# A three-step gated graph network in float32r pairs on one core: operand addresses, the order of the first loads, and the order of the first adjacency product

## Chip, cores and metric

One core of a Trainium2 chip runs the whole kernel. The metric is the device time of one execution in microseconds (us), lower is better. The kernel before takes 951.02 us (median of 3 runs, 950.61 to 951.09).

## What is computed

A batch of 16 graphs, each with 512 nodes of 256 features, goes through three gated steps with one adjacency matrix; then the input is added and each row is normalised. The in-matrix and the out-matrix are the same here, so the two halves of each `(256, 512)` weight are added first and multiplied once.

```python
for _ in range(3):
    a_in  = einsum('nm,bmd->bnd', adj, h)
    a_out = einsum('nm,bmd->bnd', adj, h)
    av = concatenate([a_in, a_out], -1)
    z  = sigmoid(lin(av, w3) + lin(h, u3))
    r  = sigmoid(lin(av, w4) + lin(h, u3))
    hv = tanh(lin(av, w5) + lin(r * h, u5))
    h  = (1 - z) * h + z * hv
out = layernorm(x + h)
```

## The kernel before

**Numbers as pairs.** Every operand of TensorE (PE) is held as two float32r tensors, `..._hi` (the rounded value) and `..._lo` (what the rounding left). A product is three matmuls into one PSUM bank, hi by hi (L428), weight hi by moving lo (L429), weight lo by moving hi (L430); lo by lo is left out. Each matmul has a 128x128 stationary operand and a 128x512 moving one.

**Units.** The 16 graphs are taken two at a time (8 pairs, two slots, even units work on slot 0, odd ones on slot 1). A pair has six units k = 0 to 5 (3 steps by 2 slots), 48 units in all. In a unit PE multiplies, in this order: u3 by the state `hT` of the slot (12 matmuls), w4 by `aT` (12), w3 by `aT` (12), w5 by `aT` (12), u5 by `rh` (12), and then the adjacency for the next unit, the rows `nat` of the other slot as the stationary operand and `adjT` as the moving one (24). That is 84 matmuls a unit; the last unit has no adjacency, and one adjacency stands ahead of the first unit, so there are 4,032. ScalarE (ACT) and VectorE (DVE) copy, split, apply the functions and update `h` meanwhile. The order on each engine is written out by hand; engines meet by semaphores only.

**Addresses.** The first 16,512 bytes of a partition are reserved, and `to_row` (L117) fills up to 18,432 = 9 x 2,048. Tensors follow one another as they are declared (L118 to L171). By their sizes, in bytes past a multiple of 2,048, the operands of PE start at:

| operand | offset |
|---|---|
| `adjT`, the weights `u3T`, `w4T`, `u5T`, `nat` and `hT` of slot 0, `aT` | 0 |
| `nat` of slot 1 and `rh` (behind `ident`, 512 bytes) | 512 |
| `w5T` (behind `small`, 128 bytes) | 640 |
| `w3T` (behind `moment_space`, 128 bytes) | 768 |
| `hT` of slot 1 (behind `stats`, 2 x 96 bytes) | 960 |

The hi and the lo of a tensor have the same offset.

**The start.** SyncE (SP) issues the loads one after the other (L313 to L319): the left half of the adjacency, the first graph `x_in[0]`, the right half, the five weights in the order u3, w4, w3, w5, u5, then `x_in[1]` and `x_mixed[1]`. PE transposes the four column tiles of the adjacency (`prepare`, L464) and between them the graph (L477). ACT casts each out of its bank to `adjT_hi` (L581), DVE subtracts for `adjT_lo` (L684, `prepare_low`). Then comes the first adjacency (L482), in which half j = 0 takes for each of the four row tiles t the three products of a pair, and half j = 1 after it. Behind it PE transposes the five weights (L484 to L492) and begins unit 0. DVE adds the weight halves in its own order (`add_weight_halves`, L689), w4, w3 and w5, before it makes `u3T_lo`, and later it transposes `x_mixed[1]` (L662) ahead of its work of unit 0.

**The end.** The last graph is transposed back by PE (L530), summed, normalised and stored in halves (L366).

Of the kernel before, what the change touches and what calls it, by code (L numbers as in the profile page):

```python
# [52 lines left out]
def gated_graph_steps_kernel(nc: bass.Bass, x, adj, w3_w, w3_b, u3_w, u3_b, w4_w, w4_b,  # L53
                             w5_w, w5_b, u5_w, u5_b, out):
    F32 = mybir.dt.float32
    F32R = mybir.dt.float32r
# [3 lines left out]
    P = 128  # L60
    B, N, D = x.shape
    STEPS = 3
    SLOTS = 2
    PAIRS = B // SLOTS
    UNITS = STEPS * SLOTS
    NT = N // P
    DT = D // P
    HALVES = 2
# [9 lines left out]
    def half(p, k, j):  # L78
        return 2 * UNITS * p + (2 * k + j + 1)
# [21 lines left out]
    with ctx:  # L101
        def sb(name, shape, dt=F32):
            return ctx.enter_context(nc.sbuf_tensor(name, shape, dt))

        def sem(name):
            return ctx.enter_context(nc.semaphore(name))


        WEIGHTS = ("u3", "w4", "w3", "w5", "u5")
        BIASES = ("w3", "w4", "w5", "u3", "u5")  # L110
# [3 lines left out]
        def pair_of(name, shape, dt):  # L114
            return [sb(f"{name}{s}", shape, dt) for s in range(SLOTS)]

        sb("to_row", [P, (-RESERVED % ROW) // 4])  # L117
        adjT_hi = sb("adjT_hi", [P, NT, N], F32R)  # L118
        adjT_lo = sb("adjT_lo", [P, NT, N], F32R)
        wT_hi, wT_lo = {}, {}  # L120
        for w in ("u3", "w4", "u5"):
            wT_hi[w] = sb(f"{w}T_hi", [P, DT, D], F32R)
            wT_lo[w] = sb(f"{w}T_lo", [P, DT, D], F32R)
        nat_hi = [sb("nat_hi0", [P, NT * D], F32R)]
        nat_lo = [sb("nat_lo0", [P, NT * D], F32R)]
        hT_hi = [sb("hT_hi0", [P, DT, N], F32R)]
        hT_lo = [sb("hT_lo0", [P, DT, N], F32R)]
        aT_hi = sb("aT_hi", [P, DT, N], F32R)
        aT_lo = sb("aT_lo", [P, DT, N], F32R)

        ident = sb("ident", [P, P])
        nat_hi.append(sb("nat_hi1", [P, NT * D], F32R))
        nat_lo.append(sb("nat_lo1", [P, NT * D], F32R))
        rh_hi = sb("rh_hi", [P, DT, N], F32R)
        rh_lo = sb("rh_lo", [P, DT, N], F32R)

        small = sb("small", [P, 32])
        bias_in = small[:, 0:10].rearrange("p (b t) -> p b t", t=DT)
        bias = small[:, 10:16].rearrange("p (g t) -> p g t", t=DT)
        minus_half = small[:, 16:20]  # L140
        minus_mean = small[:, 20:24]
        wT_hi["w5"] = sb("w5T_hi", [P, DT, D], F32R)
        wT_lo["w5"] = sb("w5T_lo", [P, DT, D], F32R)

        moment_space = sb("moment_space", [P, 32])
        moments = [moment_space[:, 8 * s:8 * s + 8].rearrange("p (t m) -> p t m", m=2) for s in range(SLOTS)]
        var_eps = [moment_space[:, 16 + 4 * s:20 + 4 * s] for s in range(SLOTS)]
        rstd = [moment_space[:, 24 + 4 * s:28 + 4 * s] for s in range(SLOTS)]
        wT_hi["w3"] = sb("w3T_hi", [P, DT, D], F32R)
        wT_lo["w3"] = sb("w3T_lo", [P, DT, D], F32R)  # L150

        stats = [sb(f"stats{s}", [P, NT, 6]) for s in range(SLOTS)]
        hT_hi.append(sb("hT_hi1", [P, DT, N], F32R))
        hT_lo.append(sb("hT_lo1", [P, DT, N], F32R))

        x_in = pair_of("x_in", [P, NT, D], F32)
        x_mixed = pair_of("x_mixed", [P, NT, D], F32)
# [30 lines left out]

        u_bank, ra_bank, z_bank, v_bank = banks[0:2], banks[2:4], banks[4:6], banks[6:8]
        PREP = [("adj", 0, 4), ("adj", 1, 5), ("adj", 2, 6), ("adj", 3, 7),  # L190
                ("u3", 0, 4), ("w4", 0, 5), ("w3", 0, 6), ("w5", 0, 7), ("u5", 0, 2)]
        SPLIT = {what: q + 1 for q, (what, i, bank) in enumerate(PREP)}


        x_loaded = [sem(f"x_loaded{s}") for s in range(SLOTS)]
# [15 lines left out]
        a_done = sem("a_done")  # L211
        last_transposed = sem("last_transposed")

        prep_hi = sem("prep_hi")
        u_copied = sem("u_copied")
        r_ready = sem("r_ready")
# [6 lines left out]
        nat_hi_ready = sem("nat_hi_ready")  # L223
# [4 lines left out]
        prep_lo = sem("prep_lo")  # L228
# [11 lines left out]
        nat_lo_ready = sem("nat_lo_ready")  # L240
        a_lo_ready = sem("a_lo_ready")
# [47 lines left out]
        def _(sp):  # L289
# [23 lines left out]
            sp.dma_start(adj_in[:, :, 0:columns], adj_rows[:, :, 0:columns]).then_inc(adj_loaded[0], 16)  # L313
            sp.dma_start(x_in[0][:, :, :], x_rows[0]).then_inc(x_loaded[0], 16)
            sp.dma_start(adj_in[:, :, columns:N], adj_rows[:, :, columns:N]).then_inc(adj_loaded[1], 16)
            for w, src in (("u3", u3_w), ("w4", w4_w), ("w3", w3_w), ("w5", w5_w), ("u5", u5_w)):
                sp.dma_start(w_in[w][:, :, :], src.rearrange("(t p) i -> p t i", p=P)).then_inc(w_loaded[w], 16)
            sp.dma_start(x_in[1][:, :, :], x_rows[1]).then_inc(x_loaded[1], 16)
# [106 lines left out]
        def _(pe):  # L425
# [11 lines left out]
                                   first and d == 0, last and d == DT - 1)  # L437
                return done

            def adjacency(p, k, j, first=False):  # L440

                s = k % SLOTS
                if not first:
                    pe.wait_ge(r_ready, half(p, k - 1, j))
                for t in range(NT):
                    if j == 0 and first and t % (NT // HALVES) == 0:
                        pe.wait_ge(nat_lo_ready, half(p, k, t // (NT // HALVES)))
                    elif j == 0 and t == 0:
                        pe.wait_ge(nat_lo_ready, half(p, k, 1))
                    if j == 0 and first:  # L450
                        pe.wait_ge(prep_lo, t + 1)
                    hi, lo = (n[s][:, t * D + j * P:t * D + (j + 1) * P] for n in (nat_hi, nat_lo))
                    done = product(ra_bank[j], hi, lo, adjT_hi[:, t, :], adjT_lo[:, t, :], t == 0, t == NT - 1)
                done.then_inc(a_done, 1)
# [16 lines left out]
            for q in range(NT):  # L471
                if q == NT // HALVES:

                    pe.wait_ge(x_loaded[0], 16)
                    for j in range(HALVES):
                        for t in range(NT):
                            done = nc.tensor.transpose(u_bank[j][:, t * P:(t + 1) * P],  # L477
                                                       x_in[0][:, t, j * P:(j + 1) * P], ident[:, :])
                        done.then_inc(x_transposed, 1)
                pe.wait_ge(adj_loaded[q // (NT // HALVES)], 16)  # L480
                prepare(q)
            for j in range(HALVES):  # L482
                adjacency(0, 0, j, first=True)
            for q in range(NT, len(PREP)):  # L484
                w = PREP[q][0]
                if w in w_sum:
                    pe.wait_ge(w_added, 1 + list(w_sum).index(w))
                else:
                    pe.wait_ge(w_loaded[w], 16)
                if w == PREP[-1][0]:  # L490
                    pe.wait_ge(a_lo_ready, half(0, 0, 0))
                prepare(q)  # L492
            pe.wait_ge(prep_lo, SPLIT["u3"])

            def pair(p, last):
                for k in range(UNITS):
                    s = k % SLOTS


                    pe.wait_ge(h_lo_ready, half(p, k, 1))  # L500
                    for j in range(HALVES):
                        weigh(u_bank[j], "u3", j, hT_hi[s], hT_lo[s]).then_inc(u_done, 1)

                    pe.wait_ge(a_lo_ready, half(p, k, 1))
                    if k == 0:
                        pe.wait_ge(prep_lo, len(PREP))
                    for j in range(HALVES):
                        weigh(ra_bank[j], "w4", j, aT_hi, aT_lo).then_inc(r_done, 1)

                    if k > 0:  # L510
                        pe.wait_ge(z_ready, half(p, k - 1, 1))
                    for j in range(HALVES):
                        weigh(z_bank[j], "w3", j, aT_hi, aT_lo).then_inc(z_done, 1)

                    if k > 0:
                        pe.wait_ge(v_ready, half(p, k - 1, 1))
                    for j in range(HALVES):
                        weigh(v_bank[j], "w5", j, aT_hi, aT_lo, last=False)
                    pe.wait_ge(rh_lo_ready, half(p, k, 1))
                    for j in range(HALVES):  # L520
                        weigh(v_bank[j], "u5", j, rh_hi, rh_lo, first=False).then_inc(v_done, 1)
                    if k < UNITS - 1 or not last:
                        for j in range(HALVES):
                            adjacency(p, k + 1, j)
                if last:

                    for j in range(HALVES):
                        pe.wait_ge(h_ready, half(p, UNITS - 1, j))
                        for t in range(NT):
                            done = nc.tensor.transpose(u_bank[j][:, t * P:(t + 1) * P],  # L530
                                                       hT[1][:, j, t * P:(t + 1) * P], ident[:, :])
                        done.then_inc(last_transposed, 1)
                else:

                    pe.wait_ge(z_ready, half(p, UNITS - 1, 1))
                    pe.wait_ge(v_ready, half(p, UNITS - 1, 1))

            with pe.Fori(0, PAIRS - 1) as p:
                pair(p, False)
            pair(PAIRS - 1, True)  # L540

        @block.scalar
# [386 lines left out]
```

## Time and profile before

| | |
|---|---|
| median of 3 runs | 951.02 us (950.61 to 951.09) |
| the profiled execution | 950.59 us, of which 948.8 us span from the first to the last instruction |
| granted TensorE clock, mean over the span | 0.994 |
| PE busy | 932.7 us, 98% of the span, 4098 matmuls and transposes |
| DVE busy | 814.4 us, 86% |
| ACT busy | 471.6 us, 50% |
| chain of work that ended last | PE 97% |

A matmul's busy time is longer than its step, since one begins before the end of the one before it. So the steps are read from the start times in the timeline: the start of a group's first matmul, subtracted from the start of the next group's first one, is the time of all matmuls in between.

### The profile page before, as it was taken

To read this page: it belongs to the slowest core of one execution; us is meant where nothing else is said; L and a number is where in the kernel's file an instruction comes from. 1 tells how busy PE (TensorE), PEld (TensorE's weight loads), DVE (VectorE), ACT (ScalarE), POOL (GpSimd) and SP (SyncE) were. 2 spreads that over 40 slices of the span, in tenths; PEclk is the share of its full clock that TensorE was granted. 3 is DMA by queue.
4 is the path that set the end of the run, shared out by engine and by line. 5 is a ranking of instruction groups with operands and counts; after the bars stand their busy time and mean duration, and the time that the engine had idled before them with its cause. 6 is when DMAs were issued, how large, how long until landed. Compare 5 with 4: busy or idle time off the path is not lost.

```text
span 948.8 us, 11675 instructions
## 1 busy us (share of the span) xinstructions
PE 932.7 (98%) x4098; PEld 765.8 (81%) x4098; DVE 814.4 (86%) x1366; ACT 471.6 (50%) x794; POOL 31.0 (3%) x37
## 2 busy tenths in 40 slices
PE   8999999999999999999999999999999999999994
PEld 7888888888888888888888888888888888888883
DVE  6878799888998889978898888988889888898877
ACT  5544555455544554455445554555445544554443
POOL 1000000000000000000000000000000000000005
PEclk9999999999999999999999999999999999999997
DMA  6321232223222322233223412243113321231111
GB/s 201 88 67 45 56 78 88 67 68 81 50 88 66 98 57 44 88 86 91 44 44 98 120 47 44 46 129 91 44 44 82 117 66 44 64 92 45 45 35 55
DMA packets 67360, 68.90 MB, mean 73 GB/s; under 512 B 5264, under 2 KB 62608, under 8 KB 67344
## 3 DMA queue, kind: packets, MB, share of 16 engines
q1 hardware_dynamic: 67184, 68.70, 26.8%
q8 instruction: 8, 0.13, 0.0%
q14 instruction: 8, 0.07, 0.0%
q0 software_dynamic: 160, 0.01, 0.0%
HBM read 19.40 MB, written 8.39 MB: 29 GB/s over the span
## 4 chain that ended last, share of the span: by engine, by line
PE 97%; POOL 1%; DMA 1%; issue 1%; DVE 1%; ACT 0%; POOLq 0%; SPq 0%; DVEq 0%
PE bank L428 32%; PE bank L430 32%; PE bank L429 32%; DMA adj_in<-in_adj_dram 1%; PE bank L464 0%; POOL hT L419 0%; POOL x_mixed L416 0%; DVE rh_lo L870 0%; POOL moment_space L404 0%; DVE y L842 0%; POOLq L101 0%; DVE bank L862 0%; ACT r_sb L610 0%; ACT z_sb L622 0%; DVE rh L866 0%
## 5 line engine op out<-in xcount | busy, mean ns | idle before, releaser
L562 ACT CAST aT_hi<-bank 128x512 fp32r<-128x512 f32 x96 | 56.6, 589 | 198.8 <-PE bank L430 198.8
L428 PE MATMUL bank<-adjT_hi,nat_hi 128*128 128x512 f32 x384 | 149.5, 389 | 0.0
L430 PE MATMUL bank<-adjT_hi,nat_lo 128*128 128x512 f32 x384 | 149.4, 389 | 0.0
L429 PE MATMUL bank<-adjT_lo,nat_hi 128*128 128x512 f32 x384 | 149.4, 389 | 0.0
L862 DVE TENSOR_TENSOR bank<-bank,u_sb 128x512 f32<-128x512 f32 x96 | 66.7, 699 | 84.6 <-PE bank L430 82.4
L590 ACT ACTIVATE v_sb<-bank,small 128x512 f32<-128x512 f32 x96 | 66.3, 690 | 85.4 <-PE bank L430 85.4
L743 DVE STREAM_TRANSPOSE h_blocks<-hT 128x512 f32<-128x512 f32 x94 | 101.9, 1084 | 0.0
L610 ACT ACTIVATE r_sb<-bank,small 128x512 f32<-128x512 f32 x96 | 65.7, 689 | 56.6 <-DVE bank L862 56.6
L597 ACT COPY u_sb<-bank 128x512 f32<-128x512 f32 x96 | 56.3, 587 | 73.8 <-PE bank L430 73.8
L428 PEld LDWEIGHTS bank<-adjT_hi,nat_hi 128*128 128x128 f32 x384 | 72.1, 188 | 15.0
L430 PEld LDWEIGHTS bank<-adjT_hi,nat_lo 128*128 128x128 f32 x384 | 72.1, 188 | 15.0
L429 PEld LDWEIGHTS bank<-adjT_lo,nat_hi 128*128 128x128 f32 x384 | 72.1, 188 | 14.9
L622 ACT ACTIVATE z_sb<-bank,small 128x512 f32<-128x512 f32 x96 | 61.9, 689 | 33.3 <-DVE bank L874 33.3
L726 DVE TENSOR_TENSOR change<-v_sb,hT 128x512 f32<-128x512 f32 x94 | 64.4, 685 | 13.9 <-ACT v_sb L590 13.9
L428 PE MATMUL bank<-aT_hi,w5T_hi 128*128 128x512 f32 x192 | 76.1, 396 | 0.0
L429 PE MATMUL bank<-aT_lo,w5T_hi 128*128 128x512 f32 x192 | 75.9, 395 | 0.0
L428 PE MATMUL bank<-rh_hi,u5T_hi 128*128 128x512 f32 x192 | 75.7, 394 | 0.0
L430 PE MATMUL bank<-aT_hi,w5T_lo 128*128 128x512 f32 x192 | 75.7, 394 | 0.0
L428 PE MATMUL bank<-hT_hi,u3T_hi 128*128 128x512 f32 x192 | 75.3, 392 | 0.0
L430 PE MATMUL bank<-hT_hi,u3T_lo 128*128 128x512 f32 x192 | 75.2, 392 | 0.0
L429 PE MATMUL bank<-hT_lo,u3T_hi 128*128 128x512 f32 x192 | 75.2, 392 | 0.0
L430 PE MATMUL bank<-rh_hi,u5T_lo 128*128 128x512 f32 x192 | 75.2, 391 | 0.0
(99 smaller groups left out, 1928.5 us busy)
## 6 DMA issues: line engine op xcount, KB each, us to landing
nat<-h_blocks SPq DMA_DIRECT2D x188, 128.0 KB, 2.6
x_in<-in_x_dram SPq DMA_DIRECT2D x16, 512.0 KB, 4.1
x_res<-x_in SPq DMA_DIRECT2D x16, 512.0 KB, 3.8
x_mixed<-in_x_dram SPq DMA_DIRECT2D x15, 512.0 KB, 3.7
hT<-x_blocks SPq DMA_DIRECT2D x60, 128.0 KB, 2.7
out_dram<-y SPq DMA_DIRECT2D x15, 512.0 KB, 4.9
adj_in<-in_adj_dram SPq DMA_DIRECT2D x2, 512.0 KB, 5.2
change<-in_L_gnn_u_w_dram SPq DMA_DIRECT2D x2, 256.0 KB, 7.8
```

Source lines behind the costliest of these rows:

```text
L428: nc.tensor.matmul(bank[:, :], w_hi, m_hi, start=first, stop=False)
L429: nc.tensor.matmul(bank[:, :], w_hi, m_lo, start=False, stop=False)
L430: return nc.tensor.matmul(bank[:, :], w_lo, m_hi, start=False, stop=last)
L562: nc.scalar.copy(aT_hi[:, j, :], ra_bank[j][:, :]).then_inc(a_hi_ready, 1)
L590: nc.scalar.activation(v_sb[:, j, :], v_bank[j][:, :], ACT.Tanh, bias=bias[:, 2, j:j + 1]).then_inc(v_ready, 1)
L597: nc.scalar.copy(u_sb[:, j, :], u_bank[j][:, :]).then_inc(u_copied, 1)
L610: nc.scalar.activation(r_sb[:, j, :], ra_bank[j][:, :], ACT.Sigmoid, bias=bias[:, 1, j:j + 1]).then_inc(r_ready, 1)
L622: nc.scalar.activation(z_sb[:, j, :], z_bank[j][:, :], ACT.Sigmoid, bias=bias[:, 0, j:j + 1]).then_inc(z_ready, 1)
L726: nc.vector.tensor_tensor(change[:, j, :], v_sb[:, j, :], hT[s][:, j, :], ALU.subtract).then_inc(diff_ready, 1)
L743: nc.vector.transpose(h_blocks[s][:, :].rearrange("p (b t d i) -> p d b t i", b=QUADS, t=NT, d=DT)[:, j], hT[s][:, j, :].rearrange("p (t j ...
L862: nc.vector.tensor_tensor(ra_bank[j][:, :], ra_bank[j][:, :], u_sb[:, j, :], ALU.add).then_inc(r_summed, 1)
```

## The change

All operands of PE are declared first, so that each starts at a multiple of 2,048 bytes; `ident` and what was packed into `small`, `moment_space` and `stats` become single tensors behind them. SP waits for the first graph to land before it issues the weights. The first adjacency takes the hi-by-hi products of both halves first, waiting for `adjT_hi` and `nat_hi` only, and then the other two products, half by half. The transposes of u5 go to bank 4 in place of bank 2, and so wait until DVE has read u3 out of bank 4 (`u3T_lo`) in place of waiting for `aT_lo`; the wait for `u3T_lo` behind them falls away. The w4 products of unit 0 wait for `w4T_lo` alone, and the wait for all weights moves to its w3 products.

```diff
-        wT_hi, wT_lo = {}, {}
-        for w in ("u3", "w4", "u5"):
-            wT_hi[w] = sb(f"{w}T_hi", [P, DT, D], F32R)
-            wT_lo[w] = sb(f"{w}T_lo", [P, DT, D], F32R)
-        nat_hi = [sb("nat_hi0", [P, NT * D], F32R)]
...
+        wT_hi = {w: sb(f"{w}T_hi", [P, DT, D], F32R) for w in WEIGHTS}
+        wT_lo = {w: sb(f"{w}T_lo", [P, DT, D], F32R) for w in WEIGHTS}
+        nat_hi = pair_of("nat_hi", [P, NT * D], F32R)
+        nat_lo = pair_of("nat_lo", [P, NT * D], F32R)
+        hT_hi = pair_of("hT_hi", [P, DT, N], F32R)
+        hT_lo = pair_of("hT_lo", [P, DT, N], F32R)
         aT_hi = sb("aT_hi", [P, DT, N], F32R)
         aT_lo = sb("aT_lo", [P, DT, N], F32R)
...
         rh_hi = sb("rh_hi", [P, DT, N], F32R)
         rh_lo = sb("rh_lo", [P, DT, N], F32R)
...
+        ident = sb("ident", [P, P])
+        bias_in = sb("bias_in", [P, len(BIASES), DT])
...
-                ("u3", 0, 4), ("w4", 0, 5), ("w3", 0, 6), ("w5", 0, 7), ("u5", 0, 2)]
+                ("u3", 0, 4), ("w4", 0, 5), ("w3", 0, 6), ("w5", 0, 7), ("u5", 0, 4)]
...
             sp.dma_start(adj_in[:, :, columns:N], adj_rows[:, :, columns:N]).then_inc(adj_loaded[1], 16)
+            sp.wait_ge(x_loaded[0], 16)
             for w, src in (("u3", u3_w), ("w4", w4_w), ("w3", w3_w), ("w5", w5_w), ("u5", u5_w)):
...
+            def first_adjacency():
+
+                def rows(n, t, j):
+                    return n[0][:, t * D + j * P:t * D + (j + 1) * P]
+
+                for j in range(HALVES):
+                    for t in range(NT):
+                        if j == 0:
+                            pe.wait_ge(prep_hi, t + 1)
+                            pe.wait_ge(nat_hi_ready, half(0, 0, t // (NT // HALVES)))
+                        nc.tensor.matmul(ra_bank[j][:, :], rows(nat_hi, t, j), adjT_hi[:, t, :],
+                                         start=t == 0, stop=False)
+                for j in range(HALVES):
+                    for t in range(NT):
+                        if j == 0:
+                            pe.wait_ge(prep_lo, t + 1)
+                            pe.wait_ge(nat_lo_ready, half(0, 0, t // (NT // HALVES)))
+                        nc.tensor.matmul(ra_bank[j][:, :], rows(nat_hi, t, j), adjT_lo[:, t, :],
+                                         start=False, stop=False)
+                        done = nc.tensor.matmul(ra_bank[j][:, :], rows(nat_lo, t, j), adjT_hi[:, t, :],
+                                                start=False, stop=t == NT - 1)
+                    done.then_inc(a_done, 1)
...
-            for j in range(HALVES):
-                adjacency(0, 0, j, first=True)
+            first_adjacency()
...
                 if w == PREP[-1][0]:
-                    pe.wait_ge(a_lo_ready, half(0, 0, 0))
+                    pe.wait_ge(prep_lo, SPLIT["u3"])
                 prepare(q)
-            pe.wait_ge(prep_lo, SPLIT["u3"])
...
                     if k == 0:
-                        pe.wait_ge(prep_lo, len(PREP))
+                        pe.wait_ge(prep_lo, SPLIT["w4"])
...
                     if k > 0:
                         pe.wait_ge(z_ready, half(p, k - 1, 1))
+                    else:
+                        pe.wait_ge(prep_lo, len(PREP))
```

## Rows read from the trace of the kernel before

**Rows 1.** The page: busy time of PE, and the chain that ended last.
```profile
PE 932.7 (98%) x4098; PEld 765.8 (81%) x4098; DVE 814.4 (86%) x1366; ACT 471.6 (50%) x794; POOL 31.0 (3%) x37
...
PE 97%; POOL 1%; DMA 1%; issue 1%; DVE 1%; ACT 0%; POOLq 0%; SPq 0%; DVEq 0%
```
**Rows 2.** Waits of PE, the longest of four (us in total, times, longest).
```profile
PE bank L530 <- DVE hT L783: 5.3, 2, 3.8
```
**Rows 3.** Timeline of PE (start us, us of one): units 0 to 2, the last unit.
```profile
16.91 0.49 PE L428 MATMUL bank<-hT_hi,u3T_hi 128*128 128x512 f32 x1
...
36.36 0.39 PE L428 MATMUL bank<-hT_hi,u3T_hi 128*128 128x512 f32 x1
...
41.90 0.39 PE L428 MATMUL bank<-aT_hi,w3T_hi 128*128 128x512 f32 x1
...
44.62 0.40 PE L428 MATMUL bank<-aT_hi,w5T_hi 128*128 128x512 f32 x1
...
50.17 0.39 PE L428 MATMUL bank<-adjT_hi,nat_hi 128*128 128x512 f32 x1
...
55.61 0.39 PE L428 MATMUL bank<-hT_hi,u3T_hi 128*128 128x512 f32 x1
...
61.05 0.39 PE L428 MATMUL bank<-aT_hi,w3T_hi 128*128 128x512 f32 x1
...
63.77 0.40 PE L428 MATMUL bank<-aT_hi,w5T_hi 128*128 128x512 f32 x1
...
69.32 0.39 PE L428 MATMUL bank<-adjT_hi,nat_hi 128*128 128x512 f32 x1
...
74.76 0.39 PE L428 MATMUL bank<-hT_hi,u3T_hi 128*128 128x512 f32 x1
...
927.97 0.40 PE L428 MATMUL bank<-aT_hi,w5T_hi 128*128 128x512 f32 x1
...
933.29 0.39 PE L430 MATMUL bank<-rh_hi,u5T_lo 128*128 128x512 f32 x1
```
**Rows 4.** Timeline of the first 20 us: PE, ACT and DVE ahead of unit 0.
```profile
4.87 1.07 PE L464 MATMUL bank<-ident,adj_in 128*128 128x128 f32 x8
...
6.29 1.09 PE L477 MATMUL bank<-ident,x_in 128*128 128x128 f32 x8 [0.35 <-DMA x_in<-in_x_dram]
...
8.27 1.09 PE L464 MATMUL bank<-ident,adj_in 128*128 128x128 f32 x8 [0.89 <-DMA adj_in<-in_adj_dram]
...
8.96 1.07 ACT L581 CAST adjT_hi<-bank 128x512 fp32r<-128x512 f32 x2 [1.30 <-PE bank L464]
9.11 0.48 PE L428 MATMUL bank<-adjT_hi,nat_hi 128*128 128x512 f32 x1
...
14.97 0.69 DVE L689 TENSOR_TENSOR u_sb<-z_sb 128x512 f32<-128x512 f32 x1
...
15.99 0.69 DVE L684 TENSOR_TENSOR u3T_lo<-bank,u3T_hi 128x512 fp32r<-128x512 f32 x1 [0.34 <-ACT u3T_hi L581]
...
16.43 0.60 PE L464 MATMUL bank<-ident,change 128*128 128x128 f32 x4
...
19.80 2.14 DVE L662 STREAM_TRANSPOSE x_blocks<-x_mixed 128x512 f32<-128x512 f32 x2
```
**Rows 5.** Timeline of SP's queue at the start: the loads that it issues.
```profile
0.76 0.45 SPq L313 DMA_DIRECT2D adj_in<-in_adj_dram  x1
...
2.35 0.51 SPq L317 DMA_DIRECT2D change<-in_L_gnn_u_w_dram  x1
...
4.21 0.47 SPq L317 DMA_DIRECT2D z_sb<-in_L_gnn_w_w_dram  x1
...
6.17 2.26 SPq L319 DMA_DIRECT2D x_mixed<-in_x_dram  x1
```
**Rows 6.** DMA issues of the first 30 us (KB each, us from issue to landing).
```profile
z_sb<-in_L_gnn_w_w_dram SPq DMA_DIRECT2D x1, 512.0 KB, 8.8
x_mixed<-in_x_dram SPq DMA_DIRECT2D x1, 512.0 KB, 11.2
```

More of the change, by code:

```diff
@@ L119, in gated_graph_steps_kernel @@
         adjT_lo = sb("adjT_lo", [P, NT, N], F32R)
-        wT_hi, wT_lo = {}, {}
-        for w in ("u3", "w4", "u5"):
-            wT_hi[w] = sb(f"{w}T_hi", [P, DT, D], F32R)
-            wT_lo[w] = sb(f"{w}T_lo", [P, DT, D], F32R)
-        nat_hi = [sb("nat_hi0", [P, NT * D], F32R)]
-        nat_lo = [sb("nat_lo0", [P, NT * D], F32R)]
-        hT_hi = [sb("hT_hi0", [P, DT, N], F32R)]
-        hT_lo = [sb("hT_lo0", [P, DT, N], F32R)]
+        wT_hi = {w: sb(f"{w}T_hi", [P, DT, D], F32R) for w in WEIGHTS}
@@ L128, in gated_graph_steps_kernel @@
+        wT_lo = {w: sb(f"{w}T_lo", [P, DT, D], F32R) for w in WEIGHTS}
[3 more added lines that the diff above has]
+        hT_lo = pair_of("hT_lo", [P, DT, N], F32R)
         aT_hi = sb("aT_hi", [P, DT, N], F32R)
         aT_lo = sb("aT_lo", [P, DT, N], F32R)
-        ident = sb("ident", [P, P])
-        nat_hi.append(sb("nat_hi1", [P, NT * D], F32R))
-        nat_lo.append(sb("nat_lo1", [P, NT * D], F32R))
@@ L134, in gated_graph_steps_kernel @@
         rh_hi = sb("rh_hi", [P, DT, N], F32R)
         rh_lo = sb("rh_lo", [P, DT, N], F32R)
[L137 to L153, printed above, removed]
@@ L154, in gated_graph_steps_kernel @@
-        hT_lo.append(sb("hT_lo1", [P, DT, N], F32R))
+        ident = sb("ident", [P, P])
+        bias_in = sb("bias_in", [P, len(BIASES), DT])
+        bias = sb("bias", [P, 3, DT])
+        minus_half = sb("minus_half", [P, NT])
+        minus_mean = sb("minus_mean", [P, NT])
+        moments = pair_of("moments", [P, NT, 2], F32)
+        var_eps = pair_of("var_eps", [P, NT], F32)
+        rstd = pair_of("rstd", [P, NT], F32)
+        stats = pair_of("stats", [P, NT, 6], F32)
         x_in = pair_of("x_in", [P, NT, D], F32)
@@ L438, in weigh, with adjacency @@
                 return done
-            def adjacency(p, k, j, first=False):
+            def first_adjacency():
[18 more added lines that the diff above has]
+                    done.then_inc(a_done, 1)
+            def adjacency(p, k, j):
                 s = k % SLOTS
-                if not first:
-                    pe.wait_ge(r_ready, half(p, k - 1, j))
+                pe.wait_ge(r_ready, half(p, k - 1, j))
                 for t in range(NT):
-                    if j == 0 and first and t % (NT // HALVES) == 0:
-                        pe.wait_ge(nat_lo_ready, half(p, k, t // (NT // HALVES)))
-                    elif j == 0 and t == 0:
+                    if j == 0 and t == 0:
                         pe.wait_ge(nat_lo_ready, half(p, k, 1))
-                    if j == 0 and first:
-                        pe.wait_ge(prep_lo, t + 1)
                     hi, lo = (n[s][:, t * D + j * P:t * D + (j + 1) * P] for n in (nat_hi, nat_lo))
```

## The prediction

> **What bounds the kernel now.** I read the page first. PE is busy for 98% of the span, and 97% of the chain that ended last is PE [rows 1]; so no other engine, and no load, sets the time between start and end. Next the waits of PE: only four, all in the first 9 us and the last 12, the largest 5.3 us in two pieces at the very end, on DVE [rows 2]. From the first matmul of unit 0 at 16.91 us to the last one at 933.29 us PE waits for nobody [rows 3]. What can be won there must come out of the matmuls' own step.
>
> So the third view is the timeline of PE, read as start times. The reader is to see that equal work doesn't take equal time [rows 3]. Three blocks of 24 matmuls:
>
> - adjacency: 50.17 to 55.61 and 69.32 to 74.76, 5.44 us both times, 226.7 ns a step.
> - u3 and w4: 36.36 to 41.90 in unit 1 (slot 1), 5.54 us; 55.61 to 61.05 in unit 2 (slot 0), 5.44 us.
> - w5 and u5: 44.62 to 50.17 and 63.77 to 69.32, 5.55 us in both slots. In the last unit, with quite other work on DVE and POOL around it, 23 steps from 927.97 to 933.29 are 5.32 us, 231.3 ns each: the same.
>
> A loss that repeats to 0.01 us whatever the neighbours do isn't a wait for an engine. It goes with the operands. The blocks at 226.7 ns hold all groups whose two operands start at offset 0 (u3 on slot 0, w4, the adjacency on `nat` of slot 0), and also `nat` of slot 1 at 512; w3 alone, 12 steps from 41.90 to 44.62 in 2.72 us, runs at 226.7 too, with `w3T` at 768. The slow blocks are those that hold `hT` of slot 1 (960), `w5T` (640) and `rh` (512). So "off the row" is not the rule, as 512 and 768 can be free; but every slow block has an operand off the row, and none that lies wholly on it is slow.
>
> **Part 1, the addresses.** After the change all groups are of the kind that is at 226.7 ns now. Saved: the w5 and u5 block 0.11 us in each of 48 units, 5.3 us; the u3 and w4 block 0.10 us in 24 odd units, 2.4 us; together 7.7. The same from the whole: 933.29 less 16.91 is 916.38 us for 4,007 steps; at 5.44/24 they would take 908.26; 8.1 us too much. Of these unit 0, 16.91 to 36.36 or 19.45 us, has 0.30 more than unit 2 with its 19.15 (55.61 to 74.76), which is a matter of the start and not of addresses; 7.8 are left. I take **7.8 us**, with 7.4 to 8.1 as its bounds for the reading of the rows. It lies wholly on the path, since PE waits for nothing beside it.
>
> Do the other engines keep up? A unit becomes 0.11 or 0.21 us shorter in 19.2, and DVE, the next one, is at 86% [rows 1]; 86% becomes 87%. Zero.
>
> The Trainium skill's page "SBUF — State Buffer" (section "Specifications (TRN2)") says that SBUF has lines of 16 bytes and that only crossing to a new line costs. All five offsets are multiples of 16, so by that page this part would give nothing and the sum would be the start alone; the block at 5.55 us beside the one at 5.44 doesn't agree with it.
>
> **Part 2, the weights behind x and adj.** The five weights, and all that is later in SP's queue (`x_in[1]`, `x_mixed[1]`, the moves of x), now stand behind a wait for the first graph. That graph has landed by 6.29 us, when PE transposes it [rows 4]; the first weight is issued then in place of 2.35 us [rows 5], so all issues come 3.95 us later. What is needed when: w5 lands at 4.21 + 8.8 = 13.0 us [rows 5, 6], and DVE adds it at 14.97 in its order, just ahead of `u3T_lo`, on which unit 0 hangs [rows 4]. Bounds of the new landing: 13.0, if the loads still run one behind the other without a gap, and 16.95, if the shift goes through whole, which would hold DVE and so PE up by 2.0 us. Between them: the first load of 512 KB took 4.1 us from its issue at 0.76 to its use at 4.87, the next one 1.42 more [rows 4, 5]; u3 by 6.3 + 4.1 = 10.4, and w4, w3, w5 at 1.42 each give 14.7 at the latest. I take **0**; the cover is 0.3 us. `x_mixed[1]` would be 3.5 steps further at 18 to 18.5, now 6.17 + 11.2 = 17.4, and DVE wants it at 19.80 [rows 4 to 6]: covered.
>
> The gain would be an earlier right half of adj, for which PE waits 0.89 us [rows 4]. It comes 8.27 less 6.29 = 1.98 us behind the graph, and the graph 1.42 behind the left half: with no weights beside it, it could come up to 0.56 earlier, or not at all if the loads run strictly in order. I take the middle, **-0.3**.
>
> **Part 3, hi by hi first.** There is no wait on a lo here to remove. But the fourth matmul now needs the fourth `adjT_hi`, the second of two casts that end at 8.96 + 1.07 = 10.03, and it is due three steps behind 9.11, at 9.79 [rows 4]; before, it was the tenth that needed it. **+0.2**, and everything behind it, the casts and `u3T_lo` too, moves along.
>
> **Part 4, u5 by way of bank 4.** Its transposes start at 16.43 now; they will wait for `u3T_lo`, 15.99 + 0.69 = 16.68 [rows 4]: **+0.25**. The split wait of w4 in unit 0 gives back part of the 0.30 that unit 0 has too much: **-0.1**, bounds 0 and -0.3.
>
> **The sum.** -7.8 + 0 - 0.3 + 0.2 + 0.25 - 0.1 = -7.75. The profiled execution, 950.59 us (948.8 span and 1.8 around it), becomes 942.8; its median stands 0.43 higher, so 951.02 becomes **943.3 us**. A difference under 0.2%, 1.9 us, can't be told from none.
>
> **Rivals.**
>
> *A, half of it (11%).* Only one of the two kinds of loss goes with the address, the other with something that stays, such as the pairing of tensors. If only w5 and u5 gain, -5.3: 945.7; if only slot 1 of u3, -2.4: 948.6. For it: 512 and 768 cost nothing, so the offset alone is no complete rule. Against: each group after the change has a twin on the row that is free of loss.
>
> *B, nothing (5%).* The slow step belongs to w5, u5 and slot 1 for another reason than where they start. Then the start alone counts, 951.02 plus 0.05: 951.1. For it speaks `rh` at 512, slow beside `nat` at 512, which isn't. Against: unit 1 and unit 2 differ in u3 by slot alone, and the slots by address alone. The skill's rule of 16-byte lines, above, would come to this.
>
> *C, slower (4%).* With all on the row, the weights being loaded and the operand being streamed start at the same place of a row in every matmul, and get in each other's way: place, the stream of PE; price, if all 4,032 steps took the 231.3 ns of w5 and u5 in place of 228.7 on the average now (916.38/4,007), 10.5 us: 961. It decides from a mean step over 228.7 ns on. Against it: u3 on slot 0, w4 and the adjacency on slot 0 have both operands on the row and are the fastest there are.
>
> *D, the whole gain, but late weights (5%).* The shift of 3.95 goes through, 2.0 us of wait: 945.3.
>
> **How the numbers follow.** The forecast gets 75%, its own range 942.3 (8.1 saved, adj early by 0.56, 0.2 more from the split wait) to 944.5 (7.4 saved, adj not early, nothing from the split wait, half a microsecond of lateness); A 11, B 5, C 4, D 5. To hold 8 in 10 with room I take 942.0 to 946.2, which takes in D and the larger half of A. Faster by over 1.9 us: the forecast, D and A, 91%; same: B, 5%; slower: C, 4%.
>
> **What would show it.** In the timeline of the changed kernel the 24 matmuls of w5 and u5 and, in odd units, of u3 and w4 should take 5.44 us; a unit 19.04. PE should still wait for nothing between unit 0 and the end. At the start: the wait for the right half of adj, a gap ahead of the fourth adjacency matmul, and u5's transposes behind `u3T_lo`. I'd be wrong if any block stays at 5.5, if the blocks on the row rise above 5.44, or if PE waits at the weights for longer than 1 us.

## The result, and the profile after

The changed kernel takes 943.49 us (median of 4 runs, 942.67 to 943.94) beside 950.82 for the one before (4 runs, 950.34 to 951.09): ratio 0.9923, 95% interval 0.9905 to 0.994. The forecast was 943.3. The profiled execution is 943.05 us with a span of 941.3.

The page's line of busy times, to hold beside [rows 1]: the engines do what they did.

```profile
PE 926.1 (98%) x4098; PEld 767.0 (81%) x4098; DVE 814.2 (86%) x1366; ACT 471.5 (50%) x794; POOL 30.8 (3%) x37
```

The waits of PE, three in all, beside [rows 2]. The two for loads are gone; one of 0.2 us for `u3T_lo` is new; between unit 0 and the end there is still none.

```profile
PE bank L534 <- DVE hT L787: 5.4, 2, 3.9
...
PE bank L468 <- DVE u3T_lo L688: 0.2, 1, 0.2
```

The timeline of PE in unit 1 and its last matmul, beside [rows 3]:

```profile
36.44 0.39 PE L414 MATMUL bank<-hT_hi,u3T_hi 128*128 128x512 f32 x1
...
41.88 0.39 PE L414 MATMUL bank<-aT_hi,w3T_hi 128*128 128x512 f32 x1
...
44.60 0.39 PE L414 MATMUL bank<-aT_hi,w5T_hi 128*128 128x512 f32 x1
...
50.04 0.39 PE L414 MATMUL bank<-adjT_hi,nat_hi 128*128 128x512 f32 x1
...
55.48 0.39 PE L414 MATMUL bank<-hT_hi,u3T_hi 128*128 128x512 f32 x1
...
925.65 0.39 PE L416 MATMUL bank<-rh_hi,u5T_lo 128*128 128x512 f32 x1
```

Every block of 24 is 5.44 us now: u3 and w4 on slot 1 (36.44 to 41.88), w5 and u5 (44.60 to 50.04), the adjacency (50.04 to 55.48); the unit is 19.04.

The start, beside [rows 4]:

```profile
5.00 1.92 PE L468 MATMUL bank<-ident,adj_in 128*128 128x128 f32 x8
...
6.71 1.53 PE L481 MATMUL bank<-ident,x_in 128*128 128x128 f32 x8
...
8.08 1.04 PE L468 MATMUL bank<-ident,adj_in 128*128 128x128 f32 x8
...
8.87 2.42 PE L436 MATMUL bank<-adjT_hi,nat_hi 128*128 128x512 f32 x8
...
14.78 0.60 PE L468 MATMUL bank<-ident,change 128*128 128x128 f32 x4
...
16.92 0.63 PE L468 MATMUL bank<-ident,change 128*128 128x128 f32 x4 [0.23 <-DVE u3T_lo L688]
...
17.30 0.48 PE L414 MATMUL bank<-hT_hi,u3T_hi 128*128 128x512 f32 x1
```

The whole account: unit 0 starts at 17.30 in place of 16.91, +0.39. From there to the last matmul it is 908.35 us (925.65 less 17.30) in place of 916.38, -8.03. Behind that 15.65 in place of 15.5, +0.15. Together -7.5, which is 948.8 less 941.3.

Of these only the middle one is far from the spread. Unit 0 starts anywhere from 16.30 to 18.09 us in the traces below, and kernels with the order of before start it at 16.91, 17.54 and 16.76 (before, the first and the third run). So a start is read here from stretches that repeat over the traces, and not from where unit 0 begins in one.

### The profile page after: what moved, and what is told of

Read it like the earlier page. It is cut to its first block, busy times and chain, and to the rows that moved or that the text cites. A ratio compares the mean times of both kernels' runs of the same rounds, so it can differ in the third digit from the quotient of the medians.

```text
span 941.3 us, 11681 instructions
## 1 busy us (share of the span) xinstructions
PE 926.1 (98%) x4098; PEld 767.0 (81%) x4098; DVE 814.2 (86%) x1366; ACT 471.5 (50%) x794; POOL 30.8 (3%) x37
## 4 chain that ended last, share of the span: by engine, by line
PE 97%; POOL 1%; issue 1%; DVE 1%; ACT 0%; POOLq 0%; DVEq 0%
PE bank L414 32%; PE bank L416 32%; PE bank L415 32%; PE bank L474 0%; PE bank L468 0%; POOL hT L405 0%; POOL x_mixed L402 0%; DVE rh_lo L874 0%; PE bank L436 0%; PE bank L445 0%; PE bank L443 0%; POOL rstd L390 0%; PE bank L481 0%; DVE y L846 0%; POOLq L101 0%
## 5 line engine op out<-in xcount | busy, mean ns | idle before, releaser
L414 PE MATMUL bank<-adjT_hi,nat_hi 128*128 128x512 f32 x376 | 146.3, 389 | 0.0
L594 ACT ACTIVATE v_sb<-bank,bias 128x512 f32<-128x512 f32 x96 | 66.2, 690 | 80.1 <-PE bank L416 80.1
L614 ACT ACTIVATE r_sb<-bank,bias 128x512 f32<-128x512 f32 x96 | 65.6, 689 | 56.2 <-DVE bank L866 56.2
L416 PEld LDWEIGHTS bank<-adjT_hi,nat_lo 128*128 128x128 f32 x376 | 70.6, 188 | 14.7
L415 PEld LDWEIGHTS bank<-adjT_lo,nat_hi 128*128 128x128 f32 x376 | 70.6, 188 | 14.7
L626 ACT ACTIVATE z_sb<-bank,bias 128x512 f32<-128x512 f32 x96 | 61.8, 690 | 33.3 <-DVE bank L878 33.3
L414 PE MATMUL bank<-aT_hi,w4T_hi 128*128 128x512 f32 x192 | 74.7, 389 | 0.0
L415 PE MATMUL bank<-aT_lo,w4T_hi 128*128 128x512 f32 x192 | 74.7, 389 | 0.0
L416 PE MATMUL bank<-aT_hi,w4T_lo 128*128 128x512 f32 x192 | 74.7, 389 | 0.0
L414 PE MATMUL bank<-aT_hi,w3T_hi 128*128 128x512 f32 x192 | 74.7, 389 | 0.0
L415 PE MATMUL bank<-aT_lo,w3T_hi 128*128 128x512 f32 x192 | 74.7, 389 | 0.0
L416 PE MATMUL bank<-aT_hi,w3T_lo 128*128 128x512 f32 x192 | 74.7, 389 | 0.0
```

Of the source, the lines that this page charges most:

```text
L414: nc.tensor.matmul(bank[:, :], w_hi, m_hi, start=first, stop=False)
L415: nc.tensor.matmul(bank[:, :], w_hi, m_lo, start=False, stop=False)
L416: return nc.tensor.matmul(bank[:, :], w_lo, m_hi, start=False, stop=last)
L594: nc.scalar.activation(v_sb[:, j, :], v_bank[j][:, :], ACT.Tanh, bias=bias[:, 2, j:j + 1]).then_inc(v_ready, 1)
L614: nc.scalar.activation(r_sb[:, j, :], ra_bank[j][:, :], ACT.Sigmoid, bias=bias[:, 1, j:j + 1]).then_inc(r_ready, 1)
L626: nc.scalar.activation(z_sb[:, j, :], z_bank[j][:, :], ACT.Sigmoid, bias=bias[:, 0, j:j + 1]).then_inc(z_ready, 1)
```

## Experiments

Beside each expectation stands what was measured; block times are read as above. Kernels 4 to 6 and 8 to 11 ran once; there the block times carry the reading, which repeat to 0.01 us from unit 1 on, and not the total. From the fourth experiment on, the seventh apart, the operands of PE are placed by a small helper that reads a table of offsets past a multiple of 2,048 (0 where none is named), and the diff is that table.

**1. The addresses alone.**

```diff
 # the kernel before, with the declarations of the changed one
+        wT_hi = {w: sb(f"{w}T_hi", [P, DT, D], F32R) for w in WEIGHTS}
...
-        wT_hi["w5"] = sb("w5T_hi", [P, DT, D], F32R)
...
```

> The kernel before with the addresses of the changed one, and nothing else of the change. Theory (the whole gain is the operands' addresses): blocks of 24 matmuls at 5.44 us everywhere, unit 0 still starting near 16.9 us, total 7.5 to 8.1 us under the kernel before, about 943. Rival (the order of the loads and of the first adjacency gives part of it): less than 7 us of gain, the rest in the other kernel.

943.66 us beside 950.66, ratio 0.9925 (0.9909 to 0.9942). All blocks at 5.44. The first matmul of unit 0 and the last of the last unit:

```profile
17.54 0.49 PE L413 MATMUL bank<-hT_hi,u3T_hi 128*128 128x512 f32 x1
...
926.09 0.39 PE L415 MATMUL bank<-rh_hi,u5T_lo 128*128 128x512 f32 x1
```

908.55 us lie between them, 7.83 less than the 916.38 before. The gain is that of the whole change; the rival falls. A miss beside it: unit 0 starts at 17.54 and not near 16.9, though the order at the start is that of before.

**2. The order alone.**

```diff
 # the changed kernel, with the declarations of the one before
-        wT_hi = {w: sb(f"{w}T_hi", [P, DT, D], F32R) for w in WEIGHTS}
...
+        wT_hi["w5"] = sb("w5T_hi", [P, DT, D], F32R)
...
```

> The changed kernel with the addresses of the one before: weights behind the first graph, hi by hi first, u5 by way of bank 4. Theory: the blocks with w5 and with hT of slot 1 are back at 5.55 and 5.54 us, unit 0 starts 0 to 0.5 us later than in the kernel before, total within 1 us of it. Rival: the order is worth something, total 1 to 3 us under the kernel before.

951.02 us, ratio 1.0003 (0.9993 to 1.0013): no difference. The slow blocks are back, w5 and u5 from 44.67 to 50.22, and unit 0 starts at 17.15. From there to the last matmul it is 916.19 us, as before.

**3. Is it the row of 2,048?**

```diff
+        sb("to_256", [P, 32])
         wT_hi["w5"] = sb("w5T_hi", [P, DT, D], F32R)
...
+        sb("to_256_b", [P, 32])
         wT_hi["w3"] = sb("w3T_hi", [P, DT, D], F32R)
...
+        sb("to_256_c", [P, 16])
         hT_hi.append(sb("hT_hi1", [P, DT, N], F32R))
```

> The kernel before with three paddings, so that w5T starts at 768, w3T at 1024 and hT of slot 1 at 1280 bytes past a row, nat of slot 1 and rh still at 512: no operand is moved onto a row. Theory (a multiple of 256 is enough, as 512 and 768 cost nothing before): all blocks at 5.44 us, total 7.5 to 8.1 us under the kernel before. Rival (only the row is free, and 512 in rh costs too): w5 and u5 stay at 5.48 us or more, the gain is under 6 us.

942.70 us, ratio 0.9916 (0.9899 to 0.9932), all blocks at 5.44. The row isn't needed: 320 bytes of padding give what the new layout gives, with five tensors left off the row. The total is 0.96 us under that of the first run, but unit 0 starts 0.78 us earlier (16.76); from there to the last matmul both take the same, 908.56 and 908.55.

**4. Can the loss be moved?**

```diff
+        OFFSET = {'w3T': 640, 'hT0': 960}
```

> The changed kernel with two operands moved off the row: w3T to 640 and hT of slot 0 to 960; w5T and hT of slot 1 stay on it. Theory (the start address makes the loss, whichever tensor has it): u3 and w4 take 5.54 us in the units of slot 0, which never lost any, and 5.44 in those of slot 1; the loss of the w5 block moves ahead to w3, 2.80 us for its 12, and runs out in w5; total 7 to 8 us over the changed kernel, about 951. Rival (w5, u5 and slot 1 lose for a reason of their own, or the pairing of tensors counts): the losses don't appear at w3 and slot 0, total within 2 us of the changed kernel.

950.35 us. The timeline of PE, slot 1 and then slot 0:

```profile
36.30 0.39 PE L426 MATMUL bank<-hT_hi,u3T_hi 128*128 128x512 f32 x1
...
41.75 0.40 PE L426 MATMUL bank<-aT_hi,w3T_hi 128*128 128x512 f32 x1
...
55.45 0.39 PE L426 MATMUL bank<-hT_hi,u3T_hi 128*128 128x512 f32 x1
...
61.00 0.40 PE L426 MATMUL bank<-aT_hi,w3T_hi 128*128 128x512 f32 x1
63.80 0.40 PE L426 MATMUL bank<-aT_hi,w5T_hi 128*128 128x512 f32 x1
```

u3 and w4 take 5.55 us on slot 0 and 5.45 on slot 1, the reverse of before, and w3, never slow till now, takes 2.80 for its 12. The loss follows the address, not the tensor.

**5 and 6. Which offsets?** First stationary operands, then moving ones.

```diff
 # the fifth
+        OFFSET = {'u3T': 64, 'w5T': 128, 'nat0': 192, 'nat1': 320}
 # the sixth
+        OFFSET = {'hT0': 64, 'hT1': 128, 'rh': 192, 'aT': 256}
```

> The changed kernel with four stationary operands moved off the row, by different amounts: u3T to 64, w5T to 128, nat of slot 0 to 192, nat of slot 1 to 320; all moving operands stay on the row. Theory (a stationary operand is free only at a multiple of 256): all four groups step at 233 ns, with a tail into the group behind; u3 costs about 0.10 us a unit, w5 0.11, the adjacency 0.16 to 0.19, together 17 to 19 us, total 960 to 963. Rival (64 or 128 is already enough for some of them, 640 was bad for another reason): one or more of the four stay at 226.7 ns, total under 958.

> The changed kernel with the moving operands moved off the row: hT of slot 0 to 64, of slot 1 to 128, rh to 192, aT to 256; all stationary ones stay on it. Theory (a multiple of 256 is free, others not): u3 steps at 233 ns in both slots and u5 too, each with a tail; w4, w3 and w5 stay at 226.7 but for tails; 0.10 us a unit each, total 9 to 10 us over the changed kernel, about 953. Rival 1 (128 is enough for a moving operand): slot 1 stays at 226.7, total about 950.5. Rival 2 (256 isn't enough for a moving operand): w4, w3 and w5 are slow as well, total over 960.

958.4 and 951.49 us, both under what I expected. The fifth, the adjacency with `nat` of slot 0 and of slot 1:

```profile
50.48 0.39 PE L426 MATMUL bank<-adjT_hi,nat_hi 128*128 128x512 f32 x1
...
55.98 0.40 PE L426 MATMUL bank<-hT_hi,u3T_hi 128*128 128x512 f32 x1
...
69.80 0.40 PE L426 MATMUL bank<-adjT_hi,nat_hi 128*128 128x512 f32 x1
...
75.40 0.40 PE L426 MATMUL bank<-hT_hi,u3T_hi 128*128 128x512 f32 x1
```

The sixth, w3 with w5, then u5, then u3 on slot 0:

```profile
41.58 0.39 PE L426 MATMUL bank<-aT_hi,w3T_hi 128*128 128x512 f32 x1
...
47.02 0.39 PE L426 MATMUL bank<-rh_hi,u5T_hi 128*128 128x512 f32 x1
49.82 0.39 PE L426 MATMUL bank<-adjT_hi,nat_hi 128*128 128x512 f32 x1
55.28 0.40 PE L426 MATMUL bank<-hT_hi,u3T_hi 128*128 128x512 f32 x1
58.04 0.40 PE L426 MATMUL bank<-aT_hi,w4T_hi 128*128 128x512 f32 x1
```

`aT` at 256 is free (5.44), `hT` of slot 1 at 128 is not (2.79 us, 36.05 to 38.84), so both rivals of the sixth fall. All offsets that are no multiple of 256 cost, but not the same: `nat` at 192 steps at 5.50/24 = 229 ns, at 320 at 5.60/24 = 233; `rh` at 192 steps at 2.80/12 = 233, `hT` at 64 at 2.76/12 = 230. So 192 is the cheap one for weights and a dear one for a stream, and 64 the other way round. That is what a distance would do, weights less stream, modulo 256: 192 for both cheap ones, 64 for both dear ones. In the fifth, `nat` at 192 is why the total is under the forecast.

**7. The wait of the weights alone.**

```diff
 # the first kernel of these, with one line more
             sp.dma_start(adj_in[:, :, columns:N], adj_rows[:, :, columns:N]).then_inc(adj_loaded[1], 16)
+            sp.wait_ge(x_loaded[0], 16)
```

> The addresses of the changed kernel and the wait of the weights for the first graph, but the first adjacency, the bank of u5 and the waits as before. Theory (the wait brings the right half of adj early by 0.2 to 0.7 us, the two other edits of the start only cost, 0.3 for hi by hi and 0.2 for the bank): unit 0 starts at 16.2 to 16.9 us, ahead of the 17.30 of the changed kernel, total 0.3 to 1 us under it, 942.4 to 943.4, which the runs alone can hardly tell. Rival (hi by hi first or bank 4 hides some lateness of the weights): unit 0 starts later than 17.3.

942.41 us (median of 5), ratio 0.9912 (0.9899 to 0.9926), the lowest of all, though no more below the changed kernel than the runs' own spread. The start:

```profile
7.39 1.09 PE L450 MATMUL bank<-ident,adj_in 128*128 128x128 f32 x8 [0.54 <-DMA adj_in<-in_adj_dram]
...
8.24 0.48 PE L414 MATMUL bank<-adjT_hi,nat_hi 128*128 128x512 f32 x1
...
13.83 0.60 PE L450 MATMUL bank<-ident,change 128*128 128x128 f32 x4
...
14.71 0.69 DVE L675 TENSOR_TENSOR u_sb<-z_sb 128x512 f32<-128x512 f32 x1 [0.53 <-DMA z_sb<-in_L_gnn_w_w_dram]
...
16.30 0.48 PE L414 MATMUL bank<-hT_hi,u3T_hi 128*128 128x512 f32 x1
```

The right half of adj is there 0.88 us earlier than before (7.39 beside 8.27), unit 0 starts at 16.30. The first adjacency takes 5.59 us, as it did before (9.11 to 14.69), beside 5.91 in the changed kernel (8.87 to 14.78). Since starts vary, all traces together: the right half, issued at 1.8 us, lands 5.5 to 6.1 us later in the ten with the wait and 6.3 to 7.0 in the three without it (before, 1, 3); the first adjacency takes 5.57 to 5.60 us in the four that have its order of before (before, 1, 3, 7) and 5.86 to 5.98 in the nine with hi by hi first. Both effects repeat. The 1.00 us by which unit 0 starts ahead of the changed kernel is not all theirs; about half of it goes with a clock that rose earlier (below, part 2).

**8. All at 960.**

```diff
+        OFFSET = {'adjT': 960, 'aT': 960, 'rh': 960, 'nat0': 960, 'nat1': 960, 'hT0': 960, 'hT1': 960, 'u3T': 960, 'w4T': 960, 'w3T': 960, 'w5T': 960, 'u5T': 960}
```

> The changed kernel with every operand of PE at 960 bytes past a row. Theory A (the loss of the weight load and that of the stream overlap): steps near 233 ns everywhere, 27 us over the changed kernel, 970. Theory B (the two losses add up): steps near 240 ns, 50 us over it, 993 or more.

943.75 us: no loss at all, and both theories fall, with all that I held so far. None of these operands is at a multiple of 256.

```profile
50.72 0.39 PE L426 MATMUL bank<-adjT_hi,nat_hi 128*128 128x512 f32 x1
...
56.16 0.39 PE L426 MATMUL bank<-hT_hi,u3T_hi 128*128 128x512 f32 x1
```

5.44 us for the adjacency, and the same for every block of 24. What the two operands of each matmul have in common is the distance 0. (The start shows something else: DVE waits 0.76 us for w5, and unit 0 starts at 17.97.)

**9. Each pair at one offset.**

```diff
+        OFFSET = {'u3T': 64, 'hT0': 64, 'hT1': 64, 'w4T': 128, 'w3T': 128, 'w5T': 128, 'aT': 128, 'u5T': 192, 'rh': 192}
```

> The changed kernel with each pair of operands at one offset, but another one for each group: u3T and hT at 64, w4T, w3T, w5T and aT at 128, u5T and rh at 192, nat and adjT on the row. The theory that a start must be a multiple of 256 fell with the kernel that has all at 960 and loses nothing. New theory (what counts is the distance between the start of the weights and that of the stream, modulo 256): steps of 226.7 ns in every group but for a few at the seams, total 942 to 945. Rival 1 (960 is a good place, 64, 128 and 192 are bad ones): u3, w4, w3, w5 and u5 at 229 to 233 ns, total 955 to 965. Rival 2 (all operands of the program must share one offset): losses in every group.

949.89 us, a miss in size. Unit 2:

```profile
55.21 0.39 PE L426 MATMUL bank<-hT_hi,u3T_hi 128*128 128x512 f32 x1
...
57.97 0.39 PE L426 MATMUL bank<-aT_hi,w4T_hi 128*128 128x512 f32 x1
...
60.73 0.39 PE L426 MATMUL bank<-aT_hi,w3T_hi 128*128 128x512 f32 x1
...
66.17 0.39 PE L426 MATMUL bank<-rh_hi,u5T_hi 128*128 128x512 f32 x1
68.94 0.39 PE L426 MATMUL bank<-adjT_hi,nat_hi 128*128 128x512 f32 x1
74.42 0.39 PE L426 MATMUL bank<-hT_hi,u3T_hi 128*128 128x512 f32 x1
```

w3 and w5, with both operands at 128, take 5.44 together: equal offsets are free wherever they lie, and rivals 1 and 2 fall. But the first group behind each change of the common offset takes 0.04 us more (u3, w4 and u5 2.76 to 2.77, the adjacency 5.48), whether it has 12 matmuls or 24. Four such seams in 48 units are 4 x 48 x 0.041 = 7.9 us; that was not in the theory. From unit 0 to the last matmul it is 916.29 us, 7.9 over the 908.35 of the changed kernel.

**10. The distances not yet seen.**

```diff
+        OFFSET = {'hT0': 224, 'hT1': 32, 'rh': 160, 'nat0': 160, 'nat1': 96, 'w5T': 32}
```

> The changed kernel with distances, weights less stream modulo 256, that no run has had yet: 32 (hT of slot 0 at 224; also w5T at 32), 224 (hT of slot 1 at 32), 96 (rh at 160; also nat of slot 1 at 96), 160 (nat of slot 0 at 160). Theory (the distance sets the loss): the two groups at 32 have one mean step, so have the two at 96, although one has its weights and the other its stream off the row; each between 226.7 and 234 ns. Rival (weights and stream off the row cost differently): the two of a distance differ by 2 ns or more.

963.62 us. In units 1 and 2:

```profile
45.35 0.39 PE L426 MATMUL bank<-aT_hi,w5T_hi 128*128 128x512 f32 x1
48.14 0.40 PE L426 MATMUL bank<-rh_hi,u5T_hi 128*128 128x512 f32 x1
50.94 0.40 PE L426 MATMUL bank<-adjT_hi,nat_hi 128*128 128x512 f32 x1
56.55 0.40 PE L426 MATMUL bank<-hT_hi,u3T_hi 128*128 128x512 f32 x1
59.35 0.40 PE L426 MATMUL bank<-aT_hi,w4T_hi 128*128 128x512 f32 x1
...
70.39 0.39 PE L426 MATMUL bank<-adjT_hi,nat_hi 128*128 128x512 f32 x1
76.00 0.39 PE L426 MATMUL bank<-hT_hi,u3T_hi 128*128 128x512 f32 x1
```

Distance 32 by the weights (w5, 45.35 to 48.14) and by the stream (u3, 56.55 to 59.35): 2.79 and 2.80 us. Distance 96 by the stream (u5, 48.14 to 50.94) and by the weights (adjacency of unit 2, 70.39 to 76.00): 2.80/12 = 233.3 and 5.61/24 = 233.8 ns. They agree. 160 (adjacency of unit 1, 50.94 to 56.55) and 224 (u3 of unit 1, 37.08 to 39.88) take 5.61 and 2.80.

**11. One pair at 64.**

```diff
+        OFFSET = {'u3T': 64, 'hT0': 64, 'hT1': 64}
```

> The changed kernel with one pair moved as a pair: u3T and both hT at 64, all else on the row, so two seams a unit (adjacency to u3, u3 to w4) in place of the four of the kernel with equal pairs. Theory (what costs there is the change of the common offset, some 41 ns at each seam, whichever offsets): u3 and w4 begin with the same run-in of about ten steps and then step at 226.7 ns; u5 and the adjacency have none; 2 x 48 x 0.041 = 3.9 us over the changed kernel, about 947.4. Rival (64 itself costs): u3 stays at 229 ns or more to its end.

946.35 us, 1 us less than expected, although unit 0 starts at 18.09, 0.79 us behind the changed kernel (w5 is late again, by 0.79). From there to the last matmul it is 910.87 us beside 908.35: 2.5 us for the seams, forecast 3.9. Unit 2:

```profile
56.33 0.39 PE L426 MATMUL bank<-hT_hi,u3T_hi 128*128 128x512 f32 x1
59.09 0.39 PE L426 MATMUL bank<-aT_hi,w4T_hi 128*128 128x512 f32 x1
...
61.82 0.39 PE L426 MATMUL bank<-aT_hi,w3T_hi 128*128 128x512 f32 x1
```

The seam into u3 costs 0.04 us again (2.76), the one out of it only 0.01 (2.73). At the first, the new weights are 64 past the old stream, at the second 192: the dear and the cheap distance of the runs before. In the ninth kernel all four seams are of distance 64 (0 to 64, 64 to 128, 128 to 192, 192 to 0), and all cost 0.04. So the theory's price at every seam, whichever offsets, was wrong. The rival falls: u3 is back at 226.7 ns after ten steps.

The measured step by distance, weights less stream, modulo 256:

| distance | ns a step | seen in |
|---|---|---|
| 0 | 226.7 | 1, 3, 7, 8, the changed kernel; 9 and 11 behind the seams |
| 32, 64, 96, 128, 160, 224 | 232.5 to 234 | `w5T` and `hT` of slot 1 of the kernel before, and 5, 6, 10 |
| 192 | 229 | 5 (`nat` of slot 0), 6 (`hT` of slot 0; 230 with its first steps) |

## Why the prediction was right, and where its reasons were not

**Part 1, the addresses (-7.8).** Right in size: -7.83 in the first run, which has nothing else of the change, forecast -7.8; in the changed kernel -8.03 with what unit 0 gained besides, forecast -7.9. The steps were read from blocks of equal work, and each group's twin on the row gave the time that it would have. The reason stated was incomplete: "every slow block has an operand off the row" is true of the kernel before, but what the runs showed in its place is that a matmul loses nothing where its two operands start at the same place modulo 256, and loses at the seven other distances tried, 32 to 224 in steps of 32. On the row the places are the same. That also explains what the prediction left as a puzzle: 512 and 768 cost nothing, being multiples of 256; and `rh` at 512 was innocent, since w5 alone makes the 5.55 us of its block and u5 only inherits a tail (in the third run `rh` still stands at 512 and the block takes 5.44).

**Part 2, the weights behind x and adj (-0.3).** The mechanism is right, its size was not: the bound of 0.56 was taken from the steps between loads, and the right half of adj lands 0.7 us earlier here. Its load in the kernel before and in the changed one, with the us from issue to landing at the end:

```profile
adj_in<-in_adj_dram SPq DMA_DIRECT2D x1, 512.0 KB, 6.4
...
adj_in<-in_adj_dram SPq DMA_DIRECT2D x1, 512.0 KB, 5.7
```

Issued at 1.80, it is there by 7.50, but PE comes to it at 8.08 only, since its first 16 transposes take 1.92 and 1.53 us in place of 1.07 and 1.09. That is TensorE's clock. The trace's clock record has the full level (2.4 GHz) from 7.71 us on, in the kernel before from 4.72 on; PE transposes from 1.96 or 1.97 us on in both. Before that moment a transpose steps at 213 ns, which goes with the lower level (1.2 GHz), behind it at 109. It is not the work of the change: in the first and the third run, with the order of before, the clock rises at 7.21 and 7.15, in the second and the seventh, with the wait of the weights, at 5.01 and 4.88. What sets the moment is not shown. So -0.24 is left (first matmul 8.87 beside 9.11), and that it lies so near the -0.3 is luck: a larger gain less a late clock.

The cover that I gave w5, 0.3 us, was too thin, and "14.7 at the latest" was wrong: in the ten traces with the wait w5 lands from 14.2 to 16.1 us. In the changed kernel it is in time (14.41); in five of the others DVE waits for it, 0.25 (2), 0.29 (6), 0.53 (7), 0.76 (8) and 0.79 us (11), in the last two behind a wait of 0.69 and 0.51 for w3. Rival D was real: from the first transposes of u3 to unit 0 the eighth and the eleventh take 3.66 us in place of the 2.52 of the changed kernel, 1.14 lost of the 2.0 of its price; the seventh takes 2.47, where the first, which has the same order but for the wait, takes 2.24.

**Part 3, hi by hi first (+0.2).** +0.33: the first adjacency takes 5.91 us beside 5.58, from 9.11 [rows 4] to the first transposes of u3 in the kernel before:

```profile
14.69 0.60 PE L464 MATMUL bank<-ident,change 128*128 128x128 f32 x4
```

The wait is the one that was forecast. The fourth matmul starts at 9.84, 0.42 us behind the third, and the load of its weights waited for the cast:

```profile
9.84 0.19 PEld L436 LDWEIGHTS bank<-adjT_hi,nat_hi 128*128 128x128 f32 x1 [0.30 <-ACT adjT_hi L585]
```

The fifth follows 0.34 us behind the fourth, 0.11 more than a step; why is not shown.

**Part 4, bank 4 for u5 (+0.25, and -0.1 back).** From the first transposes of u3 to unit 0 it is 2.52 us (14.78 to 17.30) beside 2.22 (14.69 to 16.91): +0.30, of which the wait for `u3T_lo` shows 0.23. Given back: unit 0 takes 19.14 us (17.30 to 36.44) beside 19.34 in the first run, which has the addresses alone: -0.20.

The three parts of the start come to +0.39, and +0.19 with what unit 0 gives back, forecast +0.05; the 0.15 behind the last matmul was not forecast. That is small beside part 1, and the second run bears out that it can't be told from nothing. So the forecast is sound to the size of part 1; that it hit the median within 0.2 us is luck, since kernels of one order start unit 0 up to 0.78 us apart. Two slips of the working change nothing: the low end of its own range adds up to 942.5, not 942.3, and `x_mixed[1]` at 18 to 18.5 us (18.45 measured) is 2.5 steps behind w5, not 3.5.

**The rivals.** A (half): no, both kinds went. B (nothing): the fourth run moves the loss to w3 and slot 0 by address alone. C (weights and stream at the same place collide) is the reverse of what holds: of the distances tried, the same place is the only one without loss. The row evidence against it, u3 on slot 0 as the fastest there is, was the better guide.

The Trainium skill's page "SBUF — State Buffer" (section "Specifications (TRN2)") gives SBUF lines of 16 bytes and a penalty for each crossing to a new line. The runs do not agree that this is all: in the tenth all starts are multiples of 32, and every group whose operands lie 32 to 224 apart loses 6 to 7 ns a step. The measurement decides, and it is a matter of two operands and not of one.

**What stays open.** Why the distance counts, and why 192 is cheaper than 64, is not shown by any run; nor whether distances that are no multiple of 32 lose too, nor whether the loss is the same for other types than float32r or other widths than 512. Inside a group all weights have one offset and all streams another, so the runs don't tell whether the stream that counts is the weights' own or the one that runs while they are loaded. That a seam's price goes by the distance rests on five seams of 64 and one of 192.

## What to carry to other kernels

Where PE waits for nothing, compare blocks of equal work by start times; here a block that was 2% slower wherever it stood had its cause in its operands. For matmuls of this kind, start the stationary and the moving operand at the same offset modulo 256 bytes, and keep one offset for all groups that follow one another: 320 bytes of padding did here what a new layout did. An order of loads that looks better is worth taking only with its cover: the wait for the graph brings adj in some 0.75 us earlier (mean landing 7.61 beside 8.36 us), and in two of the ten traces with it late weights take 1.14 back. And a start read from one trace says little: the moment of the clock's rise alone moved by 3 us.

## What the runs showed that I had not expected

Weights and stream off the row together, all at 960, cost nothing (943.75 us), and pairs at 64, 128 and 192 cost nothing but at the seams: 41 ns where the new weights lie 64 past the old stream modulo 256, about 12 ns where they lie 192 past it; 7.9 us in all for four seams of the first kind in each unit.
